# Two layers on one core: feed-forward and queries in one block of slots, weights of the closing stage loaded ahead

## The diff under test

The two blocks of `feed0`, the block of constants and the two of `queries1` become one block, `middle`, of 23 slots. In slot s TensorE projects tile s, feeds tile s-5 and turns tile s-6 for the queries; four tiles after that a group of keys, values and queries runs over four slots, in two shared banks of PSUM. The outcome of the attention is loaded a tile at a time in six slots. `feed1` becomes `closing`, one block of 19 slots for both batches; its weights, bias and gates are loaded by `attention1` after its first moves, its x at its own head. GpSimd clears semaphores of the stage before within the next stage. In the opening x has four slots, so no load of x waits; the joined weights are stored in one transfer, without a wait between the loads. In `attention0` the queries of step 1 come in two parts among the maxima of step 0. Cut to its core:

```diff
-                    if g >= HALVES:
-                        sp.wait_ge(s["h_psum"], TH * (g - HALVES + 1))
-                    sp.dma_start(xt[:, g % HALVES], x_in[HALF * g:HALF * (g + 1), :].rearrange("(n p) d -> p n d", p=P)).then_inc(x_in_sem[g % HALVES], 16)
+                    sp.dma_start(xt[:, g], x_in[HALF * g:HALF * (g + 1), :].rearrange("(n p) d -> p n d", p=P)).then_inc(x_in_sem[g], 16)
...
-                def store(g):
-                    sp.wait_ge(s["vo_done"], g + 1)
-                    sp.dma_start(scratch["wout0"][g], vo[:, g % 2, :]).then_inc(vo_out[g % 2], 16)
...
+                x(2)
                 sp.dma_start(wv[:], t["wv_b"]).then_inc(s["wv_in"], 16)
                 for g in range(3):
                     group(g)
-                x(2)
+                x(3)
...
+                sp.wait_ge(s["vo_done"], NG)
+                sp.dma_start(scratch["wout0"].rearrange("g p n -> p g n"), vo[:]).then_inc(s["vo_out"], 16)
...
+def lead_in():
+    pieces = [("queries", 0, u) for u in range(PJ)]
+    for u in range(UNITS):
+        pieces.append(("max", 0, u))
+        if u + 1 in (UNITS // 4, 5 * UNITS // 8):
+            pieces += [("queries", 1, i) for i in (range(3) if u < UNITS // 2 else range(3, PJ))]
+    return pieces
 def bank_order():
-    order = [("queries", t, u) for t in range(2) for u in range(PJ)] + [("max", 0, u) for u in range(UNITS)] + [("turn", 0, 0)]
...
+OSLOTS, XSLOTS, HSLOTS = 6, 6, 6
+FEED, TURN2, QUERY = 5, 6, 10
+SLOTS_M = ALL + TURN2 + 1
+def shared_uses(s):
+    uses = []
+    for g in range(GH):
+        if s == TH * g + FEED:
+            uses.append(("lt", g, 0))
+    for g in range(GH):
+        pieces = [[("kv", g, 0), ("q", g, 0)], [("kt", g, 0), ("q", g, 1)], [("q", g, 2)], [("q", g, 3)]]
+        first = TH * g + QUERY
+        for i, group in enumerate(pieces):
+            if s == min(first + i, SLOTS_M - 1):
+                uses += group
+    return uses
...
+                def outcome(n):
+                    past(sp, s["y_psum"], n + 1 - OSLOTS)
+                    b, n0 = divmod(n, TILES)
+                    sp.dma_start(o_t[:, n % OSLOTS], o_dram[b * NG:(b + 1) * NG, :, n0 * P:(n0 + 1) * P].rearrange("g p n -> p g n")).then_inc(o_in[n % OSLOTS], 16)
+                def inputs(g):
+                    past(sp, s["x1_done"], TH * (g - 1))
+                    sp.dma_start(xt[:, g % 2], x_in[HALF * g:HALF * (g + 1), :].rearrange("(n p) d -> p n d", p=P)).then_inc(x_in_sem[g % 2], 16)
...
+                outcome(0)
+                for half in range(2):
+                    sp.dma_start(wo[:, 4 * half:4 * half + 4, :], wout_dram[4 * half:4 * half + 4].rearrange("g p n -> p g n")).then_inc(wo_in[half], 16)
+                for a in range(2):
+                    sp.dma_start(gates[:, 0, a, :], k.gate_rows[0][0][a:a + 1, :].to_broadcast([P, D])).then_inc(gates_in[0], 16)
+                inputs(0)
+                outcome(1)
...
+                for slot in range(SLOTS_M):
+                    if OSLOTS <= slot + OSLOTS < ALL:
+                        outcome(slot + OSLOTS)
+                    if slot % TH == 0 and 2 <= slot // TH + 1 < GH:
+                        inputs(slot // TH + 1)
+                    if 0 <= slot - FEED < ALL:
+                        result(slot - FEED)
+                    for kind, g, m in shared_uses(slot):
+                        if kind == "q":
+                            query(g, m)
+                        if kind == "kt":
+                            key(g)
...
+                def project(n):
+                    pe.wait_ge(o_in[n % OSLOTS], 16 * (n // OSLOTS + 1))
+                    past(pe, s["gated"], n)
+                    for g in range(NG):
+                        if n == 0 and g % 4 == 0:
+                            pe.wait_ge(wo_in[g // 4], 16)
+                        mm = nc.tensor.matmul(yps[:], o_t[:, n % OSLOTS, g, :], wo[:, g, :], start=(g == 0), stop=(g == NG - 1))
+                    mm.then_inc(s["y_psum"], 1)
...
+                def turn_second(n):
+                    pe.wait_ge(s["xn2_done"], n + 1)
+                    past(pe, s["h2_done"], C * n)
+                    for c in range(C):
+                        tr = nc.tensor.transpose(h2ps[:, c, :], xn2[:, n % 2, c * P:(c + 1) * P], k.ident[:])
+                    tr.then_inc(s["h2_psum"], 1)
...
+                for slot in range(SLOTS_M):
+                    if slot < ALL:
+                        project(slot)
+                    if 0 <= slot - 1 < ALL:
+                        turn_first(slot - 1)
+                    for kind, g, m in shared_uses(slot):
+                        if kind == "lt":
+                            turn_low(g)
+                    if 0 <= slot - FEED < ALL:
+                        feed(slot - FEED)
+                    if 0 <= slot - 1 < ALL:
+                        low_products(slot - 1)
+                    if 0 <= slot - TURN2 < ALL:
+                        turn_second(slot - TURN2)
+                    for kind, g, m in shared_uses(slot):
+                        if kind == "kv":
+                            keys_values(g)
+                        if kind == "q":
+                            queries(g, m)
+                        if kind == "kt":
+                            turn_keys(g)
...
+            @block.vector
+            def _(dve):
+                def first(n):
+                    b, g, i = n // TILES, n // TH, n % TH
+                    slot = n % XSLOTS
+                    dve.wait_ge(s["y_psum"], n + 1)
+                    if n % TILES == 0:
+                        dve.wait_ge(gates_in[b], 32)
+                    past(dve, s["x2_done"], n + 1 - XSLOTS)
+                    nc.vector.tensor_tensor(x1[:, slot, :], yps[:], gates[:, b, 0, :], ALU.mult).then_inc(s["gated"], 1)
+                    dve.wait_ge(s["gated"], n + 1)
+                    if i == 0:
+                        dve.wait_ge(x_in_sem[g % 2], 16 * (g // 2 + 1))
+                    nc.vector.tensor_tensor(x1[:, slot, :], x1[:, slot, :], xt[:, g % 2, i, :], ALU.add).then_inc(s["x1_done"], 1)
+                    dve.wait_ge(s["x1_done"], n + 1)
+                    nc.vector.bn_stats(st[:, 0, n, :], x1[:, slot, :]).then_inc(s["stats_done"], 1)
+                    dve.wait_ge(s["stats_done"], n + 1)
+                    nc.vector.bn_aggr(mv[:, 0, n, :], st[:, 0, n, :]).then_inc(s["meanvar_done"], 1)
+                    dve.wait_ge(s["std_done"], n + 1)
+                    nc.vector.reciprocal(sd[:, 0, 1, n, :], sd[:, 0, 0, n, :]).then_inc(s["rstd_done"], 1)
+                    dve.wait_ge(s["rstd_done"], n + 1)
+                    past(dve, s["h_psum"], n - 1)
+                    nc.vector.tensor_scalar(xn[:, n % 2, :], x1[:, slot, :], mv[:, 0, n, 0:1], sd[:, 0, 1, n, :],
+                                            ALU.subtract, ALU.mult).then_inc(s["xn_done"], 1)
+                def second(n):
+                    b, slot = n // TILES, n % XSLOTS
+                    dve.wait_ge(s["f_psum"], n + 1)
+                    past(dve, x_out[slot], 16 * (n // XSLOTS))
+                    past(dve, s["xn2_done"], n + 1 - XSLOTS)
+                    nc.vector.tensor_tensor(x2[:, slot, :], fps[:], bias[:], ALU.add).then_inc(s["biased"], 1)
+                    dve.wait_ge(s["biased"], n + 1)
+                    nc.vector.tensor_tensor(x2[:, slot, :], x2[:, slot, :], gates[:, b, 1, :], ALU.mult).then_inc(s["gated2"], 1)
+                    dve.wait_ge(s["gated2"], n + 1)
+                    nc.vector.tensor_tensor(x2[:, slot, :], x2[:, slot, :], x1[:, slot, :], ALU.add).then_inc(s["x2_done"], 1)
+                    dve.wait_ge(s["x2_done"], n + 1)
+                    nc.vector.bn_stats(st[:, 1, n, :], x2[:, slot, :]).then_inc(s["stats2_done"], 1)
+                    dve.wait_ge(s["stats2_done"], n + 1)
+                    nc.vector.bn_aggr(mv[:, 1, n, :], st[:, 1, n, :]).then_inc(s["meanvar2_done"], 1)
+                    dve.wait_ge(s["std2_done"], n + 1)
+                    nc.vector.reciprocal(sd[:, 1, 1, n, :], sd[:, 1, 0, n, :]).then_inc(s["rstd2_done"], 1)
+                    dve.wait_ge(s["rstd2_done"], n + 1)
+                    past(dve, s["h2_psum"], n - 1)
+                    nc.vector.tensor_scalar(xn2[:, n % 2, :], x2[:, slot, :], mv[:, 1, n, 0:1], sd[:, 1, 1, n, :],
+                                            ALU.subtract, ALU.mult).then_inc(s["xn2_done"], 1)
...
+                for slot in range(SLOTS_M):
+                    if slot < ALL:
+                        first(slot)
+                    if 0 <= slot - FEED < ALL:
+                        second(slot - FEED)
+                    if slot % TH == 0 and 0 < slot <= ALL:
+                        experts(slot // TH - 1)
...
+                next_loads(sp)
...
+FEED1, LAST = 3, ALL + 3
...
+def closing_loads(sp, k, t, w_dram, s):
+    sp.dma_start(k.wo1[:], t["wo1"].rearrange("(k p) n -> p k n", p=P)).then_inc(s["wo_in"], 16)
```

(153 more changed lines are left out.)

688 lines of the change are left out of this document (312 added, 376 removed).

## The computation

```python
def layer(x, c, wmod, attention, ffn):
    mods = silu(c) @ wmod                     # six vectors a batch: shift, scale, gate, twice
    x = x + gate1 * attention(layernorm(x) * (1 + scale1) + shift1)
    return x + gate2 * ffn(layernorm(x) * (1 + scale2) + shift2)
# gate = sign(gate) * max(|gate|, 0.25)
# layer 0: attention of 32 heads on a latent of 32 and rope of 64, causal; joined with wo
#          ffn = x @ W_base.T + b + sum_e w_e * (x @ A_e) @ B_e, w = sparsemax(x @ W_router.T), 8 experts of rank 16
# layer 1: attention of 32 heads of 16 with one shared key and value, causal; then @ wo
#          ffn = x @ (W_base + 0.5 * masked Fourier update).T + b
```

## Baseline

| what | value |
|---|---|
| median of three runs (lowest, highest) | 2393.92 us (2380.11, 2401.78) |
| the profiled execution | 2393.23 us |
| its span, mean granted clock of TensorE | 2391.4 us, 0.904 |
| TensorE busy | 2041.1 us, 85% |
| VectorE, ScalarE, GpSimd busy | 1155.3, 875.1, 480.4 us |
| moved by DMA | 183.80 MB, 77 GB/s over the span |

### Profiler output for the unedited kernel

The page is one execution under the profiler, slowest core; times in us unless marked ns, Lnnn a source line. Parts: engine busy times, 40 slices in busy tenths (PEclk is TensorE's granted clock), DMA queues, the critical chain, the costliest instruction groups (busy, mean ns, idle before and its releaser), DMA issues. The chain is left out here.

```text
span 2391.4 us, 34019 instructions
## 1 busy us (share of the span) xinstructions
PE 2041.1 (85%) x12632; PEld 1169.2 (49%) x12632; DVE 1155.3 (48%) x2506; ACT 875.1 (37%) x1825; POOL 480.4 (20%) x375
## 2 busy tenths in 40 slices
PE   6648999999999999999578684856999999999578
PEld 4425666666666666656334242533444444444233
DVE  3426555555555555554023242224666676562245
ACT  3402444444444444444301011220466666566112
POOL 0021444444444444442300000000000000001000
PEclk9767999999999999999889897776799999898789
DMA  8732223222222232221140501134222222211230
GB/s 285 258 106 54 55 72 73 72 72 72 70 69 63 68 75 71 69 67 47 46 171 18 198 13 65 71 113 82 33 43 37 41 47 48 41 23 21 93 119 35
DMA packets 95047, 183.80 MB, mean 77 GB/s; under 512 B 26394, under 2 KB 31162, under 8 KB 94754
## 3 DMA queue, kind: packets, MB, share of 16 engines
q1 hardware_dynamic: 94882, 181.63, 27.9%
HBM read 95.94 MB, written 29.38 MB: 52 GB/s over the span
## 5 line engine op out<-in xcount | busy, mean ns | idle before, releaser
L912 ACT ACTIVATE at_prob<-at_scp 128x512 f32<-128x512 f32 (+1 forms) x608 | 349.3, 575 | 534.9 <-PE at_scp L1013 525.9
L946 DVE CUSTOM_DVE_ANT_0 at_junk<-at_mxp,causal 128x128 f32<-128x128 f32 (+3 forms) x512 | 240.6, 486 | 327.0 <-PE at_mxp L1022 322.8
L1543 ACT ACTIVATE as_prob<-as_scp 128x512 f32<-128x512 f32 (+2 forms) x640 | 309.3, 564 | 212.2 <-PE as_scp L1637 157.6
L1022 PE MATMUL at_mxp<-l_khi,at_qhi 96*128 96x512 f32 (+2 forms) x768 | 263.9, 409 | 6.6 <-DVE at_tm L970 6.4
L1009 PE MATMUL at_scp<-at_qhi,l_khi 97*128 97x512 f32 (+1 forms) x608 | 260.6, 429 | 8.2 <-issue 4.4
L1591 DVE TENSOR_REDUCE as_mxd<-as_mxp 128x2 f32<-128x256 f32 (+3 forms) x256 | 203.7, 821 | 118.1 <-PE as_mxp L1656 115.9
L1576 POOL TENSOR_TENSOR l_att_t<-l_att_t,as_spread 64x1024 f32<-64x1024 f32 x16 | 37.9, 2367 | 1011.9 <-DMA as_spread<-l_recips 1011.9
L1012 PE MATMUL at_scp<-at_qlo,l_khi 96*128 96x512 f32 (+1 forms) x608 | 234.9, 386 | 0.0
L1013 PE MATMUL at_scp<-at_qhi,l_klo 96*128 96x512 f32 (+1 forms) x608 | 233.9, 385 | 0.0
L1634 PE MATMUL as_scp<-as_q,l_keys 49*128 49x512 f32 (+2 forms) x640 | 215.8, 464 | 14.4 <-ACT as_prob L1543 11.9
L1651 PE MATMUL as_mxp<-l_keys,as_q 48*128 48x512 f32 (+2 forms) x768 | 189.1, 471 | 39.9 <-DMA as_q<-scratch_queries 17.1
(11 more groups left out here) (204 smaller groups left out, 2737.5 us busy)
## 6 DMA issues: line engine op xcount, KB each, us to landing
at_qhi<-at_shi SPq DMA_DIRECT2D x192, 128.0 KB, 2.4
at_qlo<-at_slo SPq DMA_DIRECT2D x192, 128.0 KB, 2.4
op_ring<-in_wmod SPq DMA_DIRECT2D x12, 1024.0 KB, 7.2
op_ring<-in_wo_t SPq DMA_DIRECT2D x8, 1024.0 KB, 12.2
at_spread<-l_recips SPq DMA_DIRECT2D x64, 128.0 KB, 2.7
l_o<-at_u_sb SPq DMA_DIRECT2D x16, 512.0 KB, 3.2
as_q<-scratch_queries SPq DMA_DIRECT2D x48, 128.0 KB, 4.7
as_q<-l_queries_b SPq DMA_DIRECT2D x48, 128.0 KB, 4.3
```

The source lines that it names most:

```text
L912: nc.scalar.activation(prob[:, x % RING0, c0:HALF], scp[x % BANKS0][:, c0:HALF], ACT.Exp).then_inc(s["exp_done"], 1)
L946: nc.vector.tensor_tensor_reduce(out=junk[:, u % 2, 0:w], in0=tile[:, 0:w], in1=k.causal[:, HALF - w:HALF], scale=1.0, scalar=LOWEST, op0= ...
L1022: nc.tensor.matmul(bank("max", t, u)[:, 0:w], qhi[t % 2][0:KR, j, qt * P:(qt + 1) * P], k.khi[0:KR, t // NG, k0:k0 + w], start=True, stop= ...
L1543: nc.scalar.activation(prob[:, x % RING1, cols], scp[x % BANKS1][:, cols], ACT.Exp).then_inc(s["exp_done"], 1)
```

## Measured

Faster: a run takes 7.2% less time than it did.

The changed kernel takes 2218.06 us, median of four runs (2217.38 to 2226.45), against 2391.86 us, median of four runs of the kernel before. The ratio is 0.9283, with a 95% interval of 0.9235 to 0.9331. The profiled execution took 2218.44 us, its span is 2216.7 us, and the mean granted clock is 0.933 (before 0.904).

A forecast was written before the change was run, and what follows sets the result against it. TensorE was taken to bound both changed stages, losing idle time at block borders; 114 us between the attentions, 26 closing, 8 opening and 7 lead-in made 155 of 2394, so 2239 us, range 2212 to 2275.

The forecast's parts named there:

- the stage between the two attentions: End of first attention to second's first matmul: TensorE's idle time at block borders goes, 477.2 to 363 us, 114 less.
- the prediction's list of the idle time: Between the attentions, 162 us idle: entry 34.1, start of second batch, waits of query blocks (30.3 the first), exit 17.1.
- The matmuls' own time: Between the attentions: the one block of slots keeps every matmul, about 303 us once the clock stays full.
- VectorE and ScalarE hide behind TensorE: Slots between the attentions: VectorE 8 us a tile against TensorE's 19, so both chains hide behind projection and feed-forward.
- fill, drain and shared banks: Between the attentions: filling, draining and the shared banks of the slots cost about 16 us.
- strongest way to the other side: TensorE waits for both chains, some 7.5 us in each of 42 slots: about 2554 us; chance of slower by over 1%: 0.015.
- Entry and exit: Between the attentions: entry shrinks to about 26 us, as half of wo and one tile suffice; exit stays near 18.
- Closing stage: After the second attention: 167.8 to 142 us, 26 less: 14 of entry, 121 of matmuls, 7 of fill and drain.
- Opening and lead-in: Before the first attention: opening ends about 8 us earlier without SyncE waits; lead-in takes 7 us less.
- The step on the lead-in: Lead-in of the first attention, 75.8 us: starts its maxima before the second queries, 7 us less.

The follow-up runs named there:

- the four experiments: Changed kernel with queries apart (2300.45 us), batches drained in one block (2244.80), closing loads at the closing block's head (2220.91), or lead-in in old order (2220.23).
- the two with 946.9 and 947.2: Changed kernel with the old blocks between the attentions (2337.31 us), or with batches drained in two blocks with their own loads (2258.36 us).

## Review

### Why the prediction was right

The forecast was 2239 us with a range of 2212 to 2275; measured were 2218 us against 2392, ratio 0.928. The direction, the stage that gains most and why were right; several terms were off in size, one gain was not forecast, and errors within the main stage cancel.

- **Main cause: the stage between the two attentions lost idle time of TensorE.** The prediction said that TensorE bounds it and that what goes is its idle time at the borders of blocks, 477 to 363 us. It went to 358. Idle time fell from 162 to 59 us, and the same matmuls took 15.6 us less at a granted clock of 0.91 in place of 0.83. About 83 of the idle time lost lay at borders; the other 21 were waits within the blocks, most of them for ScalarE's modulated tiles, which the prediction's list of the idle time passes over. With only this stage put back the kernel took 2337.3 us, and the stage 478.7.
- **The matmuls' own time: near in size, without its condition.** The prediction put 303 us "once the clock stays full", with no working for the figure. The clock did not stay full (0.91 granted), and the matmuls showed 299.4 us busy. The terms of the stage missed by -4 for the matmuls, -2 for the entry, +6 for waits while it runs and -5 for the exit; that the sum is only 5 off is partly luck.
- **Where in the stage.** The prediction did not rank the borders. With the second layer's queries taken out of the slots and put back into blocks of their own, the stage took 446.7 us, 88 of its 119 us given back: 26.7 and 18.5 us of idle TensorE at the heads of the two blocks, as x has to be stored, loaded, and normalised on VectorE before the first matmul; 14.4 us of waits for ScalarE within the blocks and 20.9 us of busy time at a lower clock are most of the rest. With the batches run one after the other in one block it took 395.1 us (37 back), and with a border and fresh loads between them 412.8 us (54 back). The first two make 125, more than the 119 of the whole, so the parts overlap; how, no run took apart.
- **VectorE and ScalarE hide behind TensorE: right once the slots are full, missed while they fill.** The forecast of 16 us for fill, drain and shared banks was too small; the trace has 22.2 us beside entry and exit, 15.1 of them four waits for the modulated tile, 3.7 us each. ScalarE's order puts the next tile's square root ahead of this tile's modulation, so TensorE also waits for VectorE's statistics of the next tile; by the trace that is about 2.2 of each 3.7 us, and it was not tested. The prediction set VectorE's 8 us of work a tile against TensorE's 19, and did not look at this order. Its strongest way to the other side, TensorE waiting for both chains in all 42 slots (2554 us), did not come: four slots of the one stage wait, and none of the closing one.
- **Entry and exit: a size off.** Forecast 26 and 18 us, measured 23.8 and 12.7. The exit is shorter, as the trace reads, because the keys of the last half are stored before its last queries, where in the old blocks they came last: there six transfers of keys stood between the last store of queries and the loads of the second attention.
- **Closing stage: right in its sum, 26 forecast and 28 measured, with two terms off.** The entry takes 17.1 us and not 14, since the last step of the attention still sends sums and reciprocals out and back and scales the result on GpSimd before the block can start; fill and drain take about 2 us and not 7, since the three projections that open the stage cover the first chain. With the closing weights loaded at the head of its own block this stage took 9.3 us more, so the loads ahead bring a third. The other 18.9 us were gained there too: one block for both batches has no second wait for weights (11.4 us before) and no waits for ScalarE's tiles (8.1 us before).
- **Opening and lead-in: 8 and 7 forecast, 8.5 and 9.5 measured.** The step on the lead-in was right in kind: in the old order of queries and maxima alone it took 75.9 us in place of 66.2. The opening was not tried by itself, so that its gain comes from the removed waits of SyncE is not shown; its trace has DMA busy at 0.81 in place of 0.76.
- **Missed: the second attention, 9.8 us shorter with the same instructions.** TensorE's busy time there fell from 532.8 to 523.9 us, so it is the clock. The loss lies in two places. The first 350 matmuls took 64.1 us at a granted 0.54 before and 60.9 at 0.60 after. From about 358 us into the stage 893 matmuls took 105.5 us at 0.89 before and 96.8 at 0.98 after, far from any border; towards the end the changed kernel gives about 2 back. What moves these spells of lower clock is open. With the whole old stage ahead of it the second attention took 574 us, but with the old query blocks ahead of it 560 us, both after the same idle wait of 18.6 us, so what directly precedes it does not explain the difference.

The span fell by 174.7 us where 155 were forecast. The 20 us beyond are 5 between the attentions, 10 in the second attention, 2.5 in the lead-in and 2 in the closing stage.

### What to carry to other kernels

At a border of blocks count for the next block everything from the last store to the first matmul: load, statistics, normalisation, turn. If that chain runs on other engines, put its stage into the slots of the one before, tile by tile; that was worth 88 us here, and letting the two batches overlap 37. In a schedule of slots look at the order within each engine's slot, too. Here an instruction that waits for the next tile stood ahead of the one that TensorE needed for this tile, and by the trace this cost about 2.2 us in each of four filling slots; the other order was not tried.

### What the runs showed of the hardware that was not expected

At the start of the second attention TensorE stays at the lower of its clocks (a granted 0.50, 1.2 GHz) for 40 us, though its matmuls show as busy for 75 to 82% of the time. The windows of the changed kernel:

```profile
1511.00:1531.00 20.00, 16.31 (x98) 8.48 (x98) 16.76 (x20) 0.00 (x0) 0.00 (x0) 0.50 1.01 236
1531.00:1551.00 20.00, 15.11 (x105) 9.13 (x105) 14.53 (x18) 4.82 (x9) 0.00 (x0) 0.50 0.23 40
1551.00:1571.00 20.00, 19.54 (x146) 10.00 (x144) 13.29 (x16) 11.50 (x24) 0.00 (x0) 0.78 0.00 1
...
1591.00:1611.00 20.00, 19.68 (x145) 9.70 (x141) 11.52 (x14) 12.70 (x26) 0.00 (x0) 0.74 0.04 8
```

Before it TensorE had been idle for 12.7 us, and within these windows it waits again and again for VectorE's maxima. The Trainium skill, "TensorE: Matmul & The Clock Gate", Part 1, says that "the default state is throttled, and activity releases the throttle"; the trace agrees in part. The clock came up only after TensorE had been at work, but it took over 40 us of work, and in the last line shown it is down to 0.74 again while TensorE shows busy for 19.68 of 20 us. So the busy time of the profile alone does not tell the clock here.

The first attention, whose instructions no kernel changes, took 946.9 to 959.4 us over the eight traces, at a mean granted clock of 0.99 to 1.00. The difference goes with one small instruction of VectorE. It joins the maxima of a step, once a step, and TensorE waits for what comes of it. It takes mostly either about 0.4 us or about 2.9 us. Two of them in the changed kernel, with what GpSimd did:

```profile
488.65 2.38 POOL L769 TENSOR_TENSOR at_u_sb<-at_u_sb,at_spread 128x1024 f32<-128x1024 f32 x1
490.60 2.92 DVE L861 TENSOR_TENSOR at_mxd<-at_mxd,at_mxf 128x16 f32<-128x16 f32 x1
490.99 1.28 POOL L747 TENSOR_TENSOR at_tm<-at_tm 128x512 f32<-128x512 f32 x1
492.23 1.26 POOL L748 TENSOR_TENSOR at_tm<-at_tm 128x512 f32<-128x512 f32 x1
...
551.24 2.38 POOL L769 TENSOR_TENSOR at_u_sb<-at_u_sb,at_spread 128x1024 f32<-128x1024 f32 x1
553.22 0.43 DVE L861 TENSOR_TENSOR at_mxd<-at_mxd,at_mxf 128x16 f32<-128x16 f32 x1
553.58 1.27 POOL L747 TENSOR_TENSOR at_tm<-at_tm 128x512 f32<-128x512 f32 x1
```

Both begin while GpSimd works on its first instruction. The short one ends as that instruction ends (553.65 and 553.62); the long one ends only when GpSimd's next two have ended as well (493.52 and 493.49). What TensorE waits for it in the first attention (us in all, times, longest), in the changed kernel and in the one with the old blocks between the attentions:

```profile
PE at_mxp L938 <- DVE at_mxd L861: 14.0, 8, 1.9
```

```profile
PE at_mxp L938 <- DVE at_mxd L861: 1.7, 1, 1.7
```

Of the 16 in a trace, 8 took over 2 us in the kernel before and in the changed one (stages of 959.4 and 958.2 us), 3 in the four experiments with a stage of 949.6 to 952.7, and 1 in the two with 946.9 and 947.2: about 1.7 us of stage for each. Behind some of them the granted clock also falls for a few us, as after the long one shown (0.86 from 487 to 499 us, against 1.00 from 549 to 561 around the short one). That VectorE is held by GpSimd here is read from the traces, and no run moved GpSimd's work.

The second attention ran in 559.0 to 574.2 us, by the clock as told above. So stages that nobody touched differ by up to 15 us, and an effect smaller than that is read from its own stage, or not at all.
